# Graph network on one core: a group's four window sums accumulate in one cleared PSUM bank, and one-hots are made six groups ahead

### What is the reference?

```python
h = relu(layernorm(x))                        # x: 12500 x 96
neigh1 = segment_sum(h[src], dst) * inv_deg   # round 0
neigh2 = segment_sum(neigh1[src], dst) * inv_deg   # round 1
x = x + 0.5 * neigh1 + 0.5 * neigh2
h = relu(layernorm(x))
def conv(x, W_msg, W_edge, W_root, b):
    msg = x[src] @ W_msg + edge_attr @ W_edge
    agg = segment_max(msg, dst)               # 0 where a node has no edge
    return agg + x @ W_root + b
c1 = leaky_relu(conv(h, W1...))               # round 2
c2 = leaky_relu(conv(c1, W2...))              # round 3
return x + c2
```

### What was edited?

The four windows of a group now share one PSUM bank and are laid at their offsets from the group's first window. ScalarE clears the bank with a copy of zeros; the first matmul starts and the next three accumulate at offsets that TensorE reads into registers; `base` holds, for batches 1 to 3, the difference to batch 0. One operation of 512 columns of VectorE (rounds 0 and 1) or ScalarE (rounds 2 and 3) then takes the bank to `comp`. There are four window banks in place of two. The rounds of sums have eight one-hot slots in place of four and make one-hots six groups ahead in place of two.

```diff
--- before.py
+++ after.py
@@ -42,7 +42,9 @@
 SLOTS = P * COLS
 RING = 8
 UNIT = 4
-HOTS = 4
+HOTS = {0: 8, 1: 8, 2: 4, 3: 4}
+AHEAD = 6
+BANKS = 4
 SCANS = 4
 SWEEPS = -(-GROUPS // RING)
 LAST = GROUPS - (SWEEPS - 1) * RING
@@ -53,7 +55,7 @@
 CHUNKS = TILES // CHUNK
 NPAD = P * TILES
 X = D + 2
-WIDE = NPAD + P
+WIDE = NPAD + W
 BIG = float(np.finfo(np.float32).max)
 EPS = 1e-5
 SLOPE = 0.01
@@ -61,8 +63,8 @@
 ARENA = 10112
 BANK = 512
 PREP_START = 3
-PREP_ALL = 13
-PREP_MAX = 17
+PREP_ALL = 14
+PREP_MAX = 18
 assert CHUNK * CHUNKS == TILES and CHUNKS % 2 == 0 and RING == 2 * UNIT and UNIT < LAST < RING
 assert 6 * COLS <= TILES * D and N < NPAD
 
@@ -128,7 +130,6 @@
         src_sb = sb("src_sb", [P, COLS], U32)
 
         meta = sb("meta", [P, 3, COLS], BF16)
-        start_b = sb("start_b", [P, COLS], BF16)
         base = sb("base", [1, COLS], I32)
         node_base = sb("node_base", [1, TILES], I32)
         base_f = sb("base_f", [1, TILES])
@@ -151,10 +152,11 @@
                                 **{c: m for c, m in zip(names, shape[1:])})
             return v, at + w
 
-        hot, at = carve(0, [P, HOTS, GRP, P])
-        tile_hot, at2 = carve(at, [P, HOTS, GRP, TILES], BF16)
-
-        fe, at = carve(at, [P, 2, UNIT * W])
+        start_b, _ = carve(0, [P, COLS], BF16)
+        hot, at2 = carve(0, [P, HOTS[0], GRP, P])
+        tile_hot, at2 = carve(at2, [P, HOTS[0], GRP, TILES], BF16)
+
+        fe, at = carve(HOTS[2] * GRP * P, [P, 2, UNIT * W])
         run, at = carve(at, [D, SCANS, W], parts=D)
         runT, at = carve(at, [P, SCANS, GRP, D])
         assert max(at, at2) <= ARENA
@@ -177,11 +179,11 @@
         rstd = sb("rstd", [P, 2, CHUNK])
         nbias = sb("nbias", [P, 2, CHUNK])
         eps = sb("eps", [P, 1])
+        zero = sb("zero", [P, 1])
         ident = sb("ident", [P, P])
         ident_b = sb("ident_b", [P, P], BF16)
         upto_b = sb("upto_b", [P, P], BF16)
         ones_b = sb("ones_b", [P, 1], BF16)
-        iota_0 = sb("iota_0", [P, P])
         iota_1 = sb("iota_1", [P, P])
         iota_b = sb("iota_b", [P, P], BF16)
         wcat = sb("wcat", [D + 1, 2, 2 * D])
@@ -190,7 +192,8 @@
         ps = ctx.enter_context(nc.psum_tensor("ps", [P, 8 * BANK], F32))
 
 
-        WIN, ROWS, RUNT, COUNT = 0, 2 * BANK, 6 * BANK, 2 * BANK
+        WIN = (0, BANK, 4 * BANK, 5 * BANK)
+        ROWS, RUNT, COUNT = 2 * BANK, 6 * BANK, 2 * BANK
 
 
         TRANS, PROD = 2 * BANK, 4 * BANK
@@ -216,7 +219,7 @@
         fe_in = sems("flags_and_edge_features_in", maxima, 2)
         ids_ready = sem("node_ids_in_rows")
         hot_ready, picked = sems("onehots_ready", rounds), sems("window_ready", rounds)
-        folded = sems("window_in_comp", rounds)
+        folded, zeroed = sems("window_in_comp", rounds), sems("window_zeroed", rounds)
         tile_ready, counted = sem("tile_onehots_ready"), sem("segments_counted")
         count_steps = sem("count_steps")
         rows_ps, scanned = sems("rows_in_psum", maxima), sems("scanned", maxima)
@@ -252,10 +255,10 @@
                 body(i, RING)
             body(SWEEPS - 1, LAST)
 
-        def numbers(engine, ap):
+        def numbers(engine, ap, top=NPAD):
 
             return nc.values_load_multi_w_load_instructions(
-                ap, engines=[engine], min_val=0, max_val=NPAD,
+                ap, engines=[engine], min_val=0, max_val=top,
                 skip_runtime_bounds_check_because="ranks are below the count of nodes")[1]
 
         block = ctx.enter_context(nc.Block())
@@ -356,9 +359,10 @@
             pool.wait_ge(const, 7)
             pool.affine_select(out=upto_b[:], in_=upto_b[:], compare_op=ALU.is_gt, fill=0.0, base=0,
                                pattern=[[0, P]], channel_multiplier=1).then_inc(const, 1)
-            for to, w, step, first in ((iota_0, P, 1, 0), (iota_1, P, 1, 1), (iota_b, P, 1, 0), (tile_at, TILES, P, 0)):
+            for to, w, step, first in ((iota_1, P, 1, 1), (iota_b, P, 1, 0), (tile_at, TILES, P, 0)):
                 pool.iota(to[:], pattern=[[step, w]], base=first, channel_multiplier=0,
                           allow_small_or_imprecise_dtypes=True).then_inc(const, 1)
+            pool.memset(zero[:], 0.0).then_inc(const, 1)
             pool.memset(comp[:], 0.0).then_inc(cleared, 1)
 
             pool.wait_ge(s_src, 16)
@@ -375,7 +379,7 @@
                                                 bass.IndirectOffsetOnAxis(src_sb[:, c:c + 1], 0)
                                                 ).then_inc(landed[r][g % RING], 16)
 
-                pool.wait_ge(folded[r], COLS)
+                pool.wait_ge(folded[r], GROUPS)
 
                 def spread(k, s):
                     if not has(k, 0):
@@ -427,6 +431,13 @@
                     norm(0, q - 1, (q - 1) % 2)
             for r in range(ROUNDS):
 
+                def clear(g, slot):
+
+                    if after(g, BANKS):
+                        act.wait_ge(folded[r], g - (BANKS - 1))
+                    w, at = X if r == 0 else D, WIN[slot % BANKS]
+                    act.copy(ps[0:w, at:at + W], zero[0:w, 0:1].to_broadcast([w, W])).then_inc(zeroed[r], 1)
+
                 def stage_ids(i, n):
                     for j in range(n):
                         g = i * RING + j
@@ -434,6 +445,11 @@
                             act.wait_ge(picked[0], g - (RING - 1))
                         act.copy(rows[:, j, :, D + 1], node1[:, bass.ds(i * (RING * GRP) + j * GRP, GRP)]
                                  ).then_inc(ids_ready, 1)
+                        clear(g, j)
+
+                def clear_windows(i, n):
+                    for j in range(n):
+                        clear(i * RING + j, j)
 
                 def copy_running(g, slot):
 
@@ -446,11 +462,11 @@
                 def windows(g, slot):
 
                     act.wait_ge(picked[r], g + 1)
-                    for j, at in enumerate(numbers(act.engine, base[0:1, bass.ds(g * GRP, GRP)])):
-                        if not (known(g) and g == 0 and j == 0):
-                            act.wait_ge(folded[r], g * GRP + j)
-                        act.copy(comp[0:D, bass.ds(at, P)], ps[0:D, WIN + slot % 2 * BANK + j * P:WIN + slot % 2 * BANK + (j + 1) * P]
-                                 ).then_inc(folded[r], 1)
+                    at, = numbers(act.engine, base[0:1, bass.ds(g * GRP, 1)])
+                    if not (known(g) and g == 0):
+                        act.wait_ge(folded[r], g)
+                    of = WIN[slot % BANKS]
+                    act.copy(comp[0:D, bass.ds(at, W)], ps[0:D, of:of + W]).then_inc(folded[r], 1)
 
                 def extract(i, n):
 
@@ -460,17 +476,29 @@
                             copy_running(g - 1, j - 1)
                         if after(g, 2):
                             windows(g - 2, j - 2)
-
+                        if not (known(g) and g + 2 >= GROUPS):
+                            clear(g + 2, j + 2)
+
+                if r:
+                    act.wait_ge(win_sb[r - 1], CHUNKS)
+                    act.wait_ge(stepA[r - 1], CHUNKS * STEPS[r - 1])
+                    if r - 1 in projected:
+                        act.wait_ge(root_sb[r - 1], CHUNKS)
                 if r == 0:
                     act.wait_ge(prep, PREP_ALL)
+                    act.wait_ge(const, 12)
                     sweeps(act, stage_ids)
-                elif r in maxima:
+                elif r == 1:
+                    sweeps(act, clear_windows)
+                else:
+                    clear(0, 0)
+                    clear(1, 1)
                     sweeps(act, extract)
                     copy_running(GROUPS - 1, LAST - 1)
                     windows(GROUPS - 2, LAST - 2)
                     windows(GROUPS - 1, LAST - 1)
 
-                act.wait_ge(folded[r], COLS)
+                act.wait_ge(folded[r], GROUPS)
                 if r == 0:
                     act.wait_ge(count_steps, 4)
 
@@ -540,28 +568,33 @@
                 m = pe.matmul(ps[0:1, 4 * BANK + a:4 * BANK + b], ones_b[:, :], start_b[:, a:b], start=True, stop=True)
             m.then_inc(ranked, 1)
 
+            def window_places(g, slot):
+
+                at = WIN[slot % BANKS]
+                offs = numbers(pe.engine, base[0:1, bass.ds(g * GRP + 1, GRP - 1)], W - P)
+                return [slice(at, at + P)] + [bass.ds(off + at, P) for off in offs]
+
             for r in range(ROUNDS):
                 def sum_windows(i, n):
 
                     w = X if r == 0 else D
                     for j in range(n):
                         g = i * RING + j
+                        places = window_places(g, j)
                         pe.wait_ge(hot_ready[r], g + 1)
                         if r == 0:
                             pe.wait_ge(ids_ready, g + 1)
                         pe.wait_ge(landed[r][j], i * (16 * GRP) + 16 * GRP)
-                        if after(g, 2):
-                            pe.wait_ge(folded[r], g * GRP - GRP)
-                        at = WIN + j % 2 * BANK
```

(58 more changed lines are left out.)

### What does the profiler show before the change?

How to read it: one execution, slowest core, us unless ns; L and a number is a source line. 1 busy time by engine, 2 the same in 40 slices (tenths; PEclk the granted TensorE clock), 3 DMA queues, 4 the chain that set the end, 5 groups by cost and what they waited for, 6 DMA issues and landing times.

```text
span 8519.9 us, 100471 instructions
## 1 busy us (share of the span) xinstructions
PE 5310.5 (62%) x25651; PEld 3953.8 (46%) x25651; DVE 3299.8 (39%) x6693; ACT 1512.6 (18%) x5073; POOL 6328.9 (74%) x6525
## 2 busy tenths in 40 slices
PE   3444444445443334433577888887887888787788
PEld 2333333333333333333555565555575555555556
DVE  5444444444433333333533333333343333333334
ACT  2000000000000000000322322322332222223223
POOL 6777777776677777777677777777767777777776
PEclk9999999999555555555678877778888788888876
DMA  3111111111211111111144443344324334443432
GB/s 87 38 38 38 38 38 38 38 38 37 58 39 39 39 39 39 39 39 39 40 94 87 91 89 87 87 92 88 87 63 95 87 87 87 92 87 88 91 88 68
DMA packets 309643, 548.56 MB, mean 64 GB/s; under 512 B 183464, under 2 KB 183464, under 8 KB 284712
## 3 DMA queue, kind: packets, MB, share of 16 engines
q0 software_dynamic: 200192, 307.90, 18.2%
q1 hardware_dynamic: 108804, 239.50, 10.9%
q10 hardware_dynamic: 548, 0.17, 0.0%
HBM read 522.27 MB, written 24.87 MB: 64 GB/s over the span
## 4 chain that ended last, share of the span: by engine, by line
POOL 67%; issue 22%; PE 7%; DMA 3%; ACT 1%; ACTq 1%; DVE 0%; DVEq 0%; POOLq 0%; SPq 0%
POOL rows L374 66%; DMA rows<-table,src_sb 2%; PE ps L578 2%; PE ps L576 2%; PE ps L600 1%; PE ps L662 1%; PE ps L638 1%; ACTq L257 0%; ACT arena L419 0%; PE ps L675 0%; ACT arena L484 0%; DMA table<-arena 0%; PE ps L589 0%; PE ps L557 0%; POOL arena L388 0%
## 5 line engine op out<-in xcount | busy, mean ns | idle before, releaser
L374 POOL DMA_INDIRECT rows<-table,src_sb x6256 | 6144.6, 982 | 1996.6 <-issue 1890.6
L557 PE MATMUL ps<-arena,rows 128*98 128x128 f32 (+1 forms) x6256 | 1577.7, 434 | 2278.4 <-DMA rows<-table,src_sb 1512.7
L557 PEld LDWEIGHTS ps<-arena,rows 128*98 128x98 f32 (+1 forms) x6256 | 1312.5, 279 | 2568.6 <-DVE comp L784 1740.5
L799 DVE TENSOR_TENSOR_SCAN arena<-arena,ps 96x512 f32<-96x512 f32 x782 | 997.5, 1276 | 2620.8 <-PE ps L578 2620.8
L784 DVE TENSOR_TENSOR comp<-comp,ps 98x128 f32 (+1 forms) x3128 | 895.5, 286 | 2388.3 <-PE ps L557 2073.1
L576 PE MATMUL ps<-arena,we 32*96 32x512 f32 x1564 | 1058.8, 762 | 796.8 <-DMA rows<-table,src_sb 647.3
L578 PEld LDWEIGHTS ps<-ident,rows 128*96 128x96 f32 x6256 | 889.7, 198 | 783.2 <-issue 783.2
L578 PE MATMUL ps<-ident,rows 128*96 128x128 f32 x6256 | 1092.5, 330 | 0.0
L767 DVE TENSOR_TENSOR arena<-iota_b,meta 128x512 f32<-128x512 bf16 x1564 | 1055.0, 675 | 34.2 <-issue 31.7
L452 ACT COPY comp<-ps 96x128 f32 x3128 | 821.2, 263 | 1127.7 <-PE ps L600 872.9
L600 PE MATMUL ps<-arena 128*96 128x128 f32 x6256 | 1007.5, 315 | 0.9 <-ACT arena L443 0.9
(11 more groups left out here) (84 smaller groups left out, 1025.7 us busy)
## 6 DMA issues: line engine op xcount, KB each, us to landing
arena<-flags SPq DMA_DIRECT2D x194, 768.0 KB, 6.4
rows<-table,src_sb POOLq DMA_INDIRECT x6256, 2.5
arena<-in_eat SPq DMA_DIRECT2D x194, 256.0 KB, 7.4
table<-arena SPq DMA_DIRECT2D x56, 336.0 KB, 2.8
out<-xs SPq DMA_DIRECT2D x13, 336.0 KB
xs<-in_x SPq DMA_DIRECT2D x6, 672.0 KB, 5.3
arena<-flags SPq DMA_DIRECT2D x2, 576.0 KB, 4.6
src_sb<-in_srcs SPq DMA_DIRECT2D x1, 782.0 KB, 5.2
```

What stands on the lines that cost most here:

```text
L374: pool.indirect_dma_start(rows[:, g % RING, j, 0:D], None, tables[r][:, :], bass.IndirectOffsetOnAxis(src_sb[:, c:c + 1], 0)).then_inc(lan ...
L557: m = pe.matmul(ps[0:w, at + k * P:at + (k + 1) * P], rows[:, j, k, 0:w], hot[:, j % HOTS, k, :], start=True, stop=True)
L799: dve.tensor_tensor_scan(run[:, slot % SCANS], fe[0:D, slot // UNIT, q * W:(q + 1) * W], ps[0:D, ROWS + slot % 2 * BANK:ROWS + slot % 2 * ...
```

### How fast was the old version?

| | before |
|---|---|
| median of the runs | 8525.26 us |
| profiled execution | 8521.62 us |
| its span | 8519.9 us |
| PE busy | 5310.5 us (62%) |
| PEld busy | 3953.8 us (46%) |
| DVE busy | 3299.8 us (39%) |
| ACT busy | 1512.6 us (18%) |
| POOL busy | 6328.9 us (74%) |
| HBM traffic | 64 GB/s over the span |

### What was predicted before the run?

The prediction took GpSimd's gathers to bound the kernel: some 80 us more from gathers beside one-hots, less 4 us saved, with a little lost at the prologue, gave 8590 us, slower by 0.8%, range 8500 to 8690.

### Faster or slower?

The edit cost 3.3% of the run time.

| | before | after |
|---|---|---|
| median | 8523.52 us (8518.97 to 8534.52) | 8802.83 us (8796.29 to 8811.67) |
| ratio, 95% interval | | 1.0328 (1.0317 to 1.0339) |
| span of the profiled execution | 8519.9 us | 8816.3 us |
| DVE busy | 3299.8 us | 2932.8 us |
| ACT busy | 1512.6 us | 2034.2 us |

What follows compares the result with a forecast made beforehand.

Steps and rivals of the forecast that it cites:

- GpSimd bounds the kernel: Wherever the change acts, 6256 row gathers of 982 ns with their issue were taken as some 8050 of 8520 us.
- The direct savings are about 4 us, one at the end of each round: At each round's end, three small folds or copies less were to save about 1 us, 4 us in all.
- Clears and register loads lie in idle time: ScalarE's clears and TensorE's register loads were expected to fall where those engines stand idle; no time was put on them.
- The wide fold brings the one-hots 0.8 to 1.1 us sooner: VectorE's four folds of 1.53 us become one of 0.7 us, so one-hots begin sooner and cover a gather's start.
- About half of the overlap is paid, some 0.1 us per group in either round and 80 us in all: Gathers of rounds 0 and 1: a pushed gather moves the next out of the way; 391 groups each, some 80 us.
- Round 1 loses about 0.1 us per group: Round 1's gathers, at 80 in 100 us before, were to lose 0.1 us in each of 391 groups.
- The sum: Whole kernel: some 80 us of held gathers, less 4 us saved, a little lost at the prologue; forecast 8590 us.
- The rounds of maxima keep their time: Rounds 2 and 3 were to keep their order of scan and one-hot, with no change of time.

### Why the prediction had the direction right and the size wrong

The main cause of the 3.3%: in round 0 VectorE's two one-hot operations, which read both inputs from SBUF, hold nearly every gather of GpSimd that starts near them until both have ended, now that they stand right behind one fold operation of 512 columns (the fold takes a group's sums from PSUM to `comp`; a one-hot is VectorE's comparison of a row of numbers with the ranks of the edges). "Held" is what a gather takes beyond its undisturbed 0.945 us. Held time of round 0's 1564 gathers rose from 74 to 368 us, and that round's gathers from 2026.1 to 2319.9 us, of a span that grew by 296 us. With the folds of the rounds of sums alone changed to one operation of 512 columns, in a kernel otherwise as before (its sums land at wrong nodes), the time was 8799 us (8803 with the whole change); with all of the change, but the fold in four operations that each wait for the one before and take 1.6 us, it was 0.9982 of the time before.

- **GpSimd bounds the kernel.** Right. The gathers' busy time rose by 299 us and the span by 296 us, while VectorE's busy time fell by 367 us.
- **The direct savings are about 4 us, one at the end of each round.** Right in the rounds of sums: from the end of the last gather to the end of the last fold 7.1 and 6.7 us passed before, 5.9 and 5.9 us after. In the rounds of maxima nothing can be told: the same stretch took 11.2 and 14.0 us before, 12.9 and 10.9 us after, and 10.7 to 14.3 us over all traces. Outside the stretches of gathers the span shrank from 470.0 to 467.4 us, but in the other kernels that rest is anything from 461 to 468 us.
- **Clears and register loads lie in idle time.** Right. With both in place, the fold at its old length and the one-hots still six ahead, round 0's gathers took 2021.8 us.
- **The wide fold brings the one-hots 0.8 to 1.1 us sooner.** Right. In round 0 the first one-hot began 2.09 us after the end of the group's matmuls before (1005.63 to 1007.72 us) and 1.19 us after it in the changed kernel (1012.29 to 1013.48 us), which are also the medians of the round; the fold fell from 1.55 to 0.69 us.
- **About half of the overlap is paid, some 0.1 us per group in either round and 80 us in all.** This is the step that failed. It priced a meeting by a gather that starts while one one-hot runs, and let the push take the next gather out of the way. What the traces of round 0 show is longer. A gather that started while the first one-hot (0.68 us) ran waited for the end of the second (0.56 us, with 0.08 us of overlap) in 205 of 209 cases. And all 170 gathers that started up to 0.4 us ahead of the first one-hot, while the fold still ran, waited for both as well, 209 of the 368 us. Before, 171 gathers in that place were not held at all, and 33 that started while the first one-hot ran went on at its end. Against starts 1.25 us apart, a block of 1.16 us with a reach of 0.4 us leaves no gap, and a push only brings the next meeting: the holds alternate over most of the round, with medians of 1.23 and 0.70 us. The hold is 0.94 us per group (368 us over 391 groups), against 0.19 us before. The rise of 0.75 us per group over 391 groups is 294 us.
- **Round 1 loses about 0.1 us per group.** Wrong: it lost nothing. Its single one-hot ends just after a gather has started; 166 gathers took over 1.0 us and were held for 0.12 us each where 54 had been held for 0.42 us, with the shortest holds 24 us in both kernels.
- **The sum.** Its own terms, 80 us and less 4 us on 8525 us, come to 8601 us, not to the 8590 us that was forecast; the 11 us are small beside the miss of some 210 us.
- **The rounds of maxima keep their time.** Right: +4.4 and +0.2 us.

That the block of two one-hots sets the size is shown by taking the second one away and leaving all else: round 0's gathers fell from 2319.9 to 1990.2 us and the kernel to 8461 us. That it is the fold ahead of them is shown by three shapes of the fold with the same one-hots. With one operation, four in a row, and four that each wait for the one before, 0.61, 0.80 and 1.51 us passed from the fold's start to the first one-hot's, and round 0's gathers were held 368, 161 and 70 us. That it is the reading of two inputs from SBUF is shown by the changed kernel with the one-hots' row of numbers put in PSUM: the same operations in the same order held round 0's gathers for 7 us, none of the 325 that started in the first 0.48 us of the first one-hot, and the kernel took 0.9892 of the time before.

The new place of the one-hots does not explain the size alone. Had the changed kernel's 209 gathers that started inside the first one-hot been held as the 33 before were (8.5 us, 0.26 us each), and the 170 ahead of it not at all, round 0 would have been held for about 58 us, an estimate from these counts, no more than before.

The Trainium skill, page "SBUF — State Buffer", section "Who interferes with whom", says that a VectorE instruction with two SBUF inputs contends with a GpSimd instruction that reads SBUF, and that one with at most one SBUF input, outside the two-port modes, does not. The runs agree: 368 us held with both inputs in SBUF, 7 us with one in PSUM, and the fold, one of whose inputs is in PSUM, held none of the 265 gathers that were 0.12 us old while it ran in that kernel. The same section reports a probe in which `tensor_tensor` did not stall a DMA of GpSimd's queue; here `tensor_tensor` stalled gathers whose indices lie in SBUF by up to 1.41 us, and for such gathers the measurement decides.

What stays open: why one-hots behind the wide fold hold gathers that start before them. That VectorE, with nothing to wait for, has its next two operations lined up while the long one still runs, and a gather gets in line behind them, would fit the counts. With four folds in a row, without waits, 98 of 102 gathers that started inside the first one-hot waited for both where VectorE came straight from the fold, and none of 24 where it had stood idle just ahead of the one-hot; of the 33 in the kernel before, 31 had such an idle VectorE ahead. But no run tested this by itself: a longer fold, an earlier one-hot and fewer waits came together, and with the numbers in PSUM only 2 gathers of round 0 started in that place (neither was held). Open too is whether it is the indices that the gather reads from SBUF that are held: no run here changed the gather. And in the rounds of maxima most of the held time (52 of 75 us in round 2 of the changed kernel) does not end with a one-hot; no run looked for what does it.

### What carries over to other kernels?

Where GpSimd's gathers set the pace, look at every operation of VectorE with two inputs in SBUF that runs beside their starts, add adjacent ones up to one block, and look also at what runs right ahead of the block: an engine that is idle 60% of the time can still cost 3%, and making one of its operations shorter can bring the others into the way. Count held time (duration beyond the undisturbed one) per stage before trusting a rate, and count it by where the gather started before naming the operation that holds it.

The better cure than placing is to take away the conflict: with one input of the one-hots in PSUM the same change became 1.1% faster than the kernel before. That is no merit of the change. The kernel before loses 98 us of held time in rounds 0 and 1, so with the same cure it might take about 8412 us, an estimate from 8510 less 98, where the changed one took 8421 us; this was not run.

### What was not expected of the hardware?

- Whether a gather is let in between two adjacent one-hots depends on what VectorE did ahead of them. Behind one fold of 512 columns 205 of 209 gathers that started inside the first waited for both (2.05 us and more in place of 0.94 for those that started with it), and so did all 170 that started up to 0.4 us ahead; in the kernel before, with four folds that wait for each other, all 33 were let in between, 31 of them where VectorE had stood idle just ahead of the first.
- A held gather ends 0.82 us after the one-hot that it waited for, wherever it started: so do 388 of the 395 held ones of round 0 in the changed kernel, within 0.02 us. It had got 0.12 us far.
- Four operations of 128 columns in a row take 0.88 us without waits and 1.59 us when each waits for the one before, against 0.69 us for one of 512: most of the four's cost was the waits.
- The undisturbed pace is 1.25 us per gather (1953.4 us for 1564); the kernel before already lost 24 to 74 us in each round to holds, 244 us in all.
